# Picks turned as four float16 rows instead of three float32 rows in a vision tower with a product-key expert layer

## The chip, the cores and the metric

The kernel runs on one core of a Trainium2 chip. The metric is the device time of one execution in microseconds (us); the median of a few runs counts. The five engines named below are TensorE (PE, with its weight loads as PEld), VectorE (DVE), ScalarE (ACT), GpSimd (POOL) and SyncE (SP, which here issues DMAs only).

## The reference, cut to what matters

64 images become 64 x 36 = 2304 tokens of 256 numbers. A patch embedding is followed by a gated recurrent block with an MLP, and then by the layer in which the change lies: a product-key mixture of single-row experts. For every token and each of 8 heads:

```
sx, ix = top_k(sim[0], 8)            # 64 first keys
sy, iy = top_k(sim[1], 8)            # 64 second keys
all_scores  = sx[:, None] + sy[None, :]          # 64 pairs
all_indices = ix[:, None] * 64 + iy[None, :]
scores, pk  = top_k(all_scores, 8)
indices     = all_indices[pk]                     # 8 of 4096 experts
h   = gelu(x . down_embed[indices])
h   = softmax(scores) * h
out = sum over heads and picks of h * up_embed[indices]
```

So each token has 64 picks, each with a place among 4096 experts and a weight.

## The kernel before

The first 320 us or so compute the tokens, the recurrent block, and the folded weights of the similarity. The rest is a loop of 9 blocks, each of two tiles of 128 tokens (an even one, r = 0, and an odd one, r = 1). There is no gather. All 4096 down products of a block are computed densely (`down`, L1009, with a gelu on ScalarE, L785). The weights of the picks are spread into a dense 128 x 32 grid per token by a matmul of two one-hot matrices (`spread`, L1125), multiplied with the gelus (`products`, L1608, on VectorE), split in two float16 parts (L794 on ScalarE, L643 on GpSimd), and summed with the up table (`up`, L1138). An expert's number is so split into a place among 128 (`at_a`) and a place among 32 (`at_b`).

For each tile VectorE finds the top 8 of 16 key sets (`top_keys`: L1514, L1516, L1521, and L1524/L1525 that make float16 of the indices), the top 8 pairs (`top_pairs`, L1535 to L1558), and from these the two places of each pick (`experts`, L1565 to L1569), which go to `picks`. GpSimd makes the softmax: `exps_step` (L607, and L610, a power), then `weights` (L622 to L627), whose last instruction writes the weights into `picks`. A `link` in GpSimd's code makes each instruction wait for the one ahead of it.

`turn_picks` (TensorE, L1111) transposes the rows of `picks` into PSUM bank 6, which it shares with the similarities, so that picks lie along partitions. `picks` holds each row twice, so that both halves of the partitions get it. `copy_turned` (ScalarE, L758 and L763) copies them to `turned` as float16, each value twice in a row, and the weights once more in float32 to `turned_w`. `hots` (VectorE) makes the low part of the weight (L1579), the one-hots (L1593 for 32 places, L1594 for 128 places) and multiplies the small one with the high and the low part of the weight (L1598, L1599, twice each for half the picks); each L1599 releases two of the four pieces of `spread`.

The order is written out by hand on each engine (`block_of_two`). TensorE, block i: spread pieces of the even tile, each followed by part of the `up` of the odd tile of the block before, with the turn of the odd tile behind the second piece; the rest of that `up`, similarities, the `up` of the even tile; then the spread pieces of the odd tile among `down`, the rest of `down`, with the turn of the next even tile among it. VectorE: products of the even tile, top search and places of the next even tile, one-hots of the odd tile, products of the odd tile, top search and places of the next odd tile, one-hots of the next even tile. GpSimd: eight product rests (L643), softmax and weights of the next even tile; eight product rests, a feature split (L635, up to the seventh block), softmax and weights of the next odd tile.

The turn waits for the places (`s_ab`), the weights (`s_pk`), the release of the rows turned before (`s_vf`) and the bank (`bank6_free`):

```
pe.wait_ge(s_ab, 2 * i + r + 1)
pe.wait_ge(s_pk, 2 * i + r + 1)
pe.wait_ge(s_vf, 2 * i + r + 1)
bank6_free(2 * i + r, sim_halves)
for m in range(3):
    ins = nc.tensor.transpose(ps[:, 6, m * P:(m + 1) * P],
                              picks[:, r, m, :, :].rearrange("p a b -> p (a b)"), ident[:, :])
```

Of the kernel before, what the change touches and what calls it, by code (L numbers as in the profile page):

```python
# [6 lines left out]
ALU = mybir.AluOpType  # L7
# [84 lines left out]
def vit_tower_kernel(nc, t):  # L92
    ctx = ExitStack()
    with ctx:
# [10 lines left out]
        ident = sb("ident", [P, P])  # L105
        row_exp = sb("row_exp", [P, PICKS])
# [83 lines left out]
        turned_w = carve(PAIRS)  # L190
        at[0] += (PH * NKEYS // 2) - P // 2 - PAIRS
# [53 lines left out]
        iota_row = sb("iota_row", [P, EA], F16)  # L245
# [12 lines left out]
        picks = sb("picks", [P, 2, 3, 2, PICKS])  # L258
        turned = sb("turned", [P, 3, PAIRS, 2], F16)
        at_a, at_b, wt_hi = turned[:, 0], turned[:, 1], turned[:, 2]  # L260
        wt_lo = sb("wt_lo", [P, PAIRS, 2], F16)
# [66 lines left out]

        folded_bias = ps[:, 6:8, :].rearrange("p a b -> p (a b)")
# [71 lines left out]
        s_b6 = sem("turn_bank_free")  # L401
# [117 lines left out]
        def _(pool):  # L519
            chain = [0]  # L520

            def link(ins):
# [6 lines left out]
                               base=0, pattern=[[-1, P]], channel_multiplier=1).then_inc(s_const, 1)  # L529
            pool.memset(exps[:, :], 1.0)  # L530
# [5 lines left out]
            pool.iota(iota_row[:, :], pattern=[[1, EA]], base=0, channel_multiplier=0,  # L536
                      allow_small_or_imprecise_dtypes=True).then_inc(s_const, 1)

            pool.wait_ge(s_const, 5)
# [74 lines left out]
            def weights(T, r):  # L614
# [3 lines left out]
                if T > 1:  # L618
# [8 lines left out]
                pool.tensor_tensor(picks[:, r, 2, :, :].rearrange("p m (h k) -> p m h k", h=HEADS),  # L627
                                   e3.unsqueeze(1).to_broadcast([P, 2, HEADS, TOPK]),
                                   inv_z[:, :].unsqueeze(1).unsqueeze(3).to_broadcast([P, 2, HEADS, TOPK]),
                                   ALU.mult).then_inc(s_pk, 1)  # L630
# [37 lines left out]
        def _(act):  # L668
# [192 lines left out]
        def _(pe):  # L861
# [3 lines left out]
            pe.wait_ge(s_const, 5)  # L865
# [204 lines left out]
            def bank6_free(turns, sim_halves):  # L1070

                if turns:
                    pe.wait_ge(s_b6, 2 * turns)
# [31 lines left out]
            def turn_picks(i, r, sim_halves):  # L1105
# [106 lines left out]
        def _(dve):  # L1212
# [239 lines left out]
            dve.wait_ge(s_const, 5)  # L1452
# [52 lines left out]
            def top_keys(T, lk):  # L1505
# [18 lines left out]
                V.tensor_scalar(top_f[:, 0:HEADS, :], top_i[:, 0:HEADS, :], 2.0, None, ALU.mult)  # L1524
                V.tensor_copy(top_f[:, HEADS:PH, :], top_i[:, HEADS:PH, :])  # L1525
# [192 lines left out]
```

## Time and profile before

| what | value |
|---|---|
| median of 3 runs | 859.04 us (858.32 to 859.36) |
| the profiled execution | 862.45 us, span 860.5 us |
| PE busy | 787.5 us (92%) |
| DVE busy | 724.8 us (84%) |
| POOL busy | 541.2 us (63%) |
| ACT busy | 350.7 us (41%) |
| the turn's transposes, L1111 | 54, in 18 turns |

The span goes from the first to the last instruction of the profiled execution. Busy shares are means over the whole span; the loop has shares of its own. In a timeline each line is a start, a duration, the engine, the line of the kernel, the operation, what it writes from what it reads, and a count where several are merged; idle time ahead of it stands in brackets with what ended it.

### The profile page before, as it was taken

The numbers are of one execution on the slowest core, as the hardware profiler recorded it, in microseconds if no ns is written. First come the engines' busy times: TensorE is split into PE (matmuls) and PEld (weight loads), VectorE is DVE, ScalarE is ACT, GpSimd is POOL, SyncE is SP. The second block draws the span as 40 slices with busy tenths as digits, with TensorE's granted clock in tenths as the row PEclk, the third lists the DMA queues.
The fourth block names the chain that finished last, engine by engine and source line by source line (L and its number), as shares of the span: only waits on it lengthen the run. The fifth ranks groups of instructions, "written<-read, shape, count | busy, mean of one in ns | idle before, by whom it ended". The sixth has DMA issues, their size and how long they took to land.

```text
span 860.5 us, 23450 instructions
## 1 busy us (share of the span) xinstructions
PE 787.5 (92%) x9750; PEld 630.1 (73%) x9750; DVE 724.8 (84%) x2406; ACT 350.7 (41%) x571; POOL 541.2 (63%) x356
## 2 busy tenths in 40 slices
PE   7888999889998968875999999999999999999878
PEld 5655768747777846663887887888878878888767
DVE  3876796765898678999899999999999999999880
ACT  0374430364322224631356075363461752634530
POOL 0210521111422109899899899998998999989872
PEclk9999999999999979996999999999999999999999
DMA  8902004910011050000000000000000000000000
GB/s 344 364 8 99 19 37 190 352 52 1 18 39 55 2 207 13 3 2 13 26 4 15 26 3 15 27 13 19 12 14 26 3 14 27 14 14 3 14 15 14
DMA packets 14267, 45.97 MB, mean 53 GB/s; under 512 B 1872, under 2 KB 10704, under 8 KB 12624
## 3 DMA queue, kind: packets, MB, share of 16 engines
q1 hardware_dynamic: 13152, 44.05, 13.5%
q8 instruction: 77, 1.26, 0.6%
q10 hardware_dynamic: 1008, 0.42, 0.2%
q14 instruction: 30, 0.25, 0.1%
HBM read 33.19 MB, written 11.27 MB: 52 GB/s over the span
## 4 chain that ended last, share of the span: by engine, by line
PE 52%; DVE 39%; issue 4%; POOL 2%; ACT 2%; DMA 1%; DVEq 0%
PE ps L1138 21%; PE ps L1125 7%; PE ps L1009 6%; DVE arena L1594 5%; PE ps L958 5%; PE ps L938 4%; DVE top_i L1521 3%; PE ps L1095 3%; DVE arena L1326 3%; DVE arena L1307 2%; DVE top_v L1514 2%; DVE pick L1539 2%; DVE arena L1325 2%; DVE arena L1516 2%; PE ps L1038 2%
## 5 line engine op out<-in xcount | busy, mean ns | idle before, releaser
L1009 PE MATMUL ps<-arena 128*128 128x256 f16 x1728 | 201.2, 276 | 2.6 <-ACT arena L785 2.4
L1138 PE MATMUL ps<-arena 128*128 128x256 f16 x1728 | 200.5, 275 | 1.5 <-DVE arena L1617 1.5
L1009 PEld LDWEIGHTS ps<-arena 128*128 128x128 f16 x1728 | 168.7, 99 | 27.8 <-ACT arena L785 3.6
L1138 PEld LDWEIGHTS ps<-arena 128*128 128x128 f16 x1728 | 166.8, 98 | 26.1 <-issue 3.6
L610 POOL TENSOR_TENSOR exps<-row_exp,exps_in 128x56 f32<-128x56 f32 x18 | 166.9, 9274 | 1.4
L544 POOL TENSOR_TENSOR rstd<-var_eps,neg_half 128x3 f32<-128x3 f32 x24 | 23.0, 960 | 183.7 <-DVE var_eps L1301 183.5
L785 ACT ACTIVATE arena<-ps,act_scale 128x512 f32<-128x512 f32 x144 | 98.6, 686 | 82.9 <-PE ps L1009 81.8
L643 POOL TENSOR_TENSOR arena<-arena 128x512 f16<-128x512 f32 x96 | 130.4, 1394 | 0.5 <-ACT arena L794 0.5
L794 ACT ACTIVATE arena<-arena 128x512 f16<-128x512 f32 x96 | 68.9, 778 | 87.6 <-DVE arena L1608 87.2
L958 PE MATMUL ps<-arena 128*128 128x384 f16 x504 | 88.0, 334 | 9.7 <-DVE arena L1281 4.5
L1125 PEld LDWEIGHTS ps<-arena 64*128 64x128 f16 x4608 | 62.9, 93 | 36.1 <-DVE arena L1599 22.3
L1125 PE MATMUL ps<-arena 64*128 64x32 f16 x4608 | 70.3, 174 | 18.2 <-DVE arena L1599 16.0
L958 PEld LDWEIGHTS ps<-arena 128*128 128x128 f16 x504 | 49.7, 100 | 45.5 <-issue 6.1
L1594 DVE TENSOR_TENSOR arena<-iota_row,turned 128x8192 f16<-128x8192 f16 x18 | 80.6, 4478 | 0.6
L1608 DVE SCALAR_TENSOR_TENSOR arena<-arena,prod_scale,ps 128x512 f32<-128x512 f32 x96 | 67.3, 744 | 14.2 <-PE ps L1125 13.7
L974 PE MATMUL ps<-arena 128*128 128x256 f32 x288 | 64.3, 381 | 3.3 <-issue 1.9
L643 POOL TENSOR_TENSOR arena<-ring_more,arena 128x512 f16<-128x512 f32 x48 | 63.4, 1347 | 4.6 <-ACT arena L794 4.6
L773 ACT ACTIVATE arena<-ps,sim_out 128x512 f32<-128x512 f32 x36 | 24.7, 687 | 100.4 <-PE ps L1095 96.1
L974 PEld LDWEIGHTS ps<-arena 128*128 128x128 f32 x288 | 53.9, 190 | 11.7 <-issue 4.8
L938 PE MATMUL ps<-arena 128*128 128x256 f32 x216 | 52.2, 403 | 6.9 <-DVE arena L1338 3.6
L1521 DVE FIND_INDEX8 top_i<-top_v,arena 128x8 uint16<-128x64 f32 x288 | 56.2, 213 | 0.0
L1095 PE MATMUL ps<-w_sim,arena 128*128 128x512 f16 x216 | 55.1, 393 | 0.8 <-DVE arena L1491 0.8
(183 smaller groups left out, 1132.2 us busy)
## 6 DMA issues: line engine op xcount, KB each, us to landing
arena<-in_patches SPq DMA_DIRECT2D x4, 1152.0 KB, 12.6
arena<-in_up SPq DMA_DIRECT2D x1, 4096.0 KB, 26.7
up_parts_dram<-arena SPq DMA_DIRECT2D x1, 4096.0 KB, 11.2
arena<-in_down SPq DMA_DIRECT2D x1, 4096.0 KB, 13.9
arena<-up_parts_dram SPq DMA_DIRECT2D x1, 4096.0 KB, 12.3
arena<-in_patches SPq DMA_DIRECT2D x6, 384.0 KB, 12.3
resid_dram<-arena SPq DMA_DIRECT2D x6, 384.0 KB, 2.3
feat_dram<-arena SPq DMA_DIRECT2D x6, 384.0 KB, 2.8
```

The lines of the kernel that those rows point to most:

```text
L610: pool.tensor_tensor(exps[:, :].rearrange("p (h k) -> p h k", h=HEADS)[:, :, 1:TOPK], row_exp[:, 0:HEADS * (TOPK - 1)].rearrange("p (h k) ...
L643: pool.tensor_tensor(act_parts[:, par, :, at:at + 16, 1], ring_slot(i, r, ch), act_parts[:, par, :, at:at + 16, 0], ALU.subtract).then_inc ...
L785: nc.scalar.activation(acts[:, par, 2 * q:2 * q + 2, :], ps[:, q % 2, :].rearrange("p (b n) -> p b n", b=2), ACT.Gelu_apprx_tanh, scale=ac ...
L938: ins = nc.tensor.matmul(row_slot(j), patches[:, k, j, c, :], w_tok[:, c, :], start=(c == 0), stop=(c == KC - 1))
L958: ins = nc.tensor.matmul(out_slot(OUT_USE[kind, k] + n), w[:, v, c, n * P:(n + 1) * P], cols[:, n_c % 2, x, c * BLK:(c + 1) * BLK], start= ...
L974: ins = nc.tensor.matmul(row_slot(j), hidden[:, n, j * P:(j + 1) * P], w_mlp2[:, n, :], start=(n == 0), stop=(n == HC - 1))
L1009: ins = nc.tensor.matmul(ps[:, q % 2, b * GT:(b + 1) * GT], down_parts[:, 2 * q + b, w, c * EA:(c + 1) * EA], parts[:, x, c * GT:(c + 1) * ...
L1095: ins = nc.tensor.matmul(ps[:, 6, :], parts[:, x, c * GT + r * P:c * GT + (r + 1) * P], w_sim[:, w, c, n * 512:(n + 1) * 512], start=(m == ...
L1125: ins = nc.tensor.matmul(ps[:, 2 + u % 2 * 2 + m, p * EB:(p + 1) * EB], hot_a[p0:p0 + PAIRS, tt, :], part[p0:p0 + PAIRS, tt, :], start=(n ...
L1138: ins = nc.tensor.matmul(ps[:, 7, r * DIM:(r + 1) * DIM], act_parts[:, par, b, r * P:(r + 1) * P, x], up_parts[:, b, w, :], start=(b == 0 ...
L1521: ins = V.max_index(top_i[:, h, :], top_v[:, h, :], sims[:, h * NKEYS:(h + 1) * NKEYS])
L1594: V.tensor_tensor(pairwise(hot_a), places_row(EA), of_pick(at_a, EA), ALU.is_equal)
```

## The change

The float32 rows of `picks` become float16, and there are four: the two places and the two parts of the weight. GpSimd multiplies the weights out once (64 instead of 128 results), writes their float16 rounding as one row, twice, and the rest as another, twice. The turn is four float16 transposes with a float16 identity, which land in half the PSUM space. ScalarE copies all four rows in one instruction for each half of the partitions; the float32 copy, its semaphore `s_b6` and VectorE's subtraction for the low part go. VectorE writes the first place times 32, so that the doubling of the first index goes from `top_keys`, and the row of 128 numbers that it is compared with counts in steps of 32. Two constants are new at the start. The release `s_vf` moves from the subtraction to the one-hot of the first place.

```diff
-        picks = sb("picks", [P, 2, 3, 2, PICKS])
-        turned = sb("turned", [P, 3, PAIRS, 2], F16)
-        at_a, at_b, wt_hi = turned[:, 0], turned[:, 1], turned[:, 2]
-        wt_lo = sb("wt_lo", [P, PAIRS, 2], F16)
+        picks = sb("picks", [P, 2, 4, 2, PICKS], F16)
+        pick_w = sb("pick_w", [P, PICKS])
+        turned = sb("turned", [P, 4, PAIRS, 2], F16)
+        at_a, at_b, wt_hi, wt_lo = [turned[:, m] for m in range(4)]
+        turn_bank = ps[:, 6, 0:2 * P].bitcast(F16).rearrange("p (m n) -> p m n", m=4)
...
+            pool.tensor_copy(ident_h[:, :], ident[:, :]).then_inc(s_const, 1)
+            pool.iota(iota_a[:, :], pattern=[[EB, EA]], base=0, channel_multiplier=0,
...
-                pool.tensor_tensor(picks[:, r, 2, :, :].rearrange("p m (h k) -> p m h k", h=HEADS),
-                                   e3.unsqueeze(1).to_broadcast([P, 2, HEADS, TOPK]),
-                                   inv_z[:, :].unsqueeze(1).unsqueeze(3).to_broadcast([P, 2, HEADS, TOPK]),
-                                   ALU.mult).then_inc(s_pk, 1)
+                link(pool.tensor_tensor(pick_w[:, :].rearrange("p (h k) -> p h k", h=HEADS), e3,
+                                        inv_z[:, :].unsqueeze(2).to_broadcast([P, HEADS, TOPK]), ALU.mult))
+                w_2 = pick_w[:, :].unsqueeze(1).to_broadcast([P, 2, PICKS])
+                link(pool.tensor_copy(picks[:, r, 2, :, :], w_2))
+                pool.tensor_tensor(picks[:, r, 3, :, :], w_2, picks[:, r, 2, :, :], ALU.subtract).then_inc(s_pk, 1)
...
-                        ps[p0:p0 + PAIRS, 6, 0:3 * P].rearrange("p (c n) -> p c n", c=3)[:, :, p0:p0 + PAIRS]
-                        .unsqueeze(3).to_broadcast([PAIRS, 3, PAIRS, 2]),
+                        turn_bank[p0:p0 + PAIRS, :, p0:p0 + PAIRS].unsqueeze(3).to_broadcast([PAIRS, 4, PAIRS, 2]),
                         ACT.Copy).then_inc(s_tv, 1)
-                    nc.scalar.activation(turned_w[p0:p0 + PAIRS, :],
-                                         ps[p0:p0 + PAIRS, 6, 2 * P + p0:2 * P + p0 + PAIRS],
-                                         ACT.Copy).then_inc(s_b6, 1)
...
-                for m in range(3):
-                    ins = nc.tensor.transpose(ps[:, 6, m * P:(m + 1) * P],
-                                              picks[:, r, m, :, :].rearrange("p a b -> p (a b)"), ident[:, :])
+                for m in range(4):
+                    ins = nc.tensor.transpose(turn_bank[:, m, :],
+                                              picks[:, r, m, :, :].rearrange("p a b -> p (a b)"),
+                                              ident_h[:, :])
...
-                V.tensor_scalar(top_f[:, 0:HEADS, :], top_i[:, 0:HEADS, :], 2.0, None, ALU.mult)
-                V.tensor_copy(top_f[:, HEADS:PH, :], top_i[:, HEADS:PH, :])
+                V.tensor_copy(top_f[:, :, :], top_i[:, :, :])
...
-                twice_x, key_y = keys_xy[:, 0, :], keys_xy[:, 1, :]
-                lk(V.tensor_scalar(upper[:, :], key_y, float(EB), None, ALU.is_ge))
-                V.tensor_tensor(picks[:, r, 0, :, :], twice_x.unsqueeze(1).to_broadcast([P, 2, PICKS]),
-                                upper[:, :].unsqueeze(1).to_broadcast([P, 2, PICKS]), ALU.add) \
-                    .then_inc(s_simsf, 1)
-                V.scalar_tensor_tensor(out=picks[:, r, 1, :, :],
-                                       in0=upper[:, :].unsqueeze(1).to_broadcast([P, 2, PICKS]), scalar=-float(EB),
-                                       in1=key_y.unsqueeze(1).to_broadcast([P, 2, PICKS]),
-                                       op0=ALU.mult, op1=ALU.add).then_inc(s_ab, 1)
+                key_x, key_y = keys_xy[:, 0, :], keys_xy[:, 1, :]
+                lk(V.tensor_scalar(upper[:, :], key_y, float(EB), float(EB), ALU.is_ge, ALU.mult))
+                upper_2 = upper[:, :].unsqueeze(1).to_broadcast([P, 2, PICKS])
+                V.scalar_tensor_tensor(out=picks[:, r, 0, :, :], in0=key_x.unsqueeze(1).to_broadcast([P, 2, PICKS]),
+                                       scalar=2.0 * EB, in1=upper_2, op0=ALU.mult, op1=ALU.add).then_inc(s_simsf, 1)
+                V.tensor_tensor(picks[:, r, 1, :, :], key_y.unsqueeze(1).to_broadcast([P, 2, PICKS]), upper_2,
+                                ALU.subtract).then_inc(s_ab, 1)
...
-                dve.wait_ge(s_b6, 2 * T + 2)
-                V.tensor_tensor(wt_lo[:, :, :], turned_w.unsqueeze(2).to_broadcast([P, PAIRS, 2]),
-                                wt_hi, ALU.subtract).then_inc(s_vf, 1)
...
-                V.tensor_tensor(pairwise(hot_a), places_row(EA), of_pick(at_a, EA), ALU.is_equal)
+                V.tensor_tensor(pairwise(hot_a), places_row(iota_a, EA), of_pick(at_a, EA), ALU.is_equal) \
+                    .then_inc(s_vf, 1)
```

## Rows read from the trace of the kernel before

**Rows 1.** Windows view, 500 to 550 us: length, busy PE PEld DVE ACT POOL, clock, DMA.

```profile
500.00:550.00 50.00, 49.72 (x654) 41.08 (x647) 47.89 (x197) 23.29 (x40) 45.67 (x26) 1.00 0.06 18
```

**Rows 2.** Chain that ended last, one block's length: start, duration, what.

```profile
579.72 0.70 DVE arena L1599
580.47 0.97 PE ps L1125 x64
...
638.01 0.96 PE ps L1125 x64
```

**Rows 3.** Timeline of TensorE in the same block.

```profile
580.47 0.97 PE L1125 MATMUL ps<-arena 64*128 64x32 f16 x64 [0.55 <-DVE arena L1599]
...
583.85 0.52 PE L1111 MATMUL ps<-ident,picks 128*128 128x128 f32 x3
...
591.66 5.40 PE L1138 MATMUL ps<-arena 128*128 128x256 f16 x48
```

**Rows 4.** Timeline of GpSimd in the same block.

```profile
565.14 1.16 POOL L635 TENSOR_TENSOR arena<-feat,arena 128x512 f16<-128x512 f32 x1
...
577.36 1.78 POOL L622 TENSOR_TENSOR exps_in<-exps 128x32 f32<-128x32 f32 x1
...
581.20 2.07 POOL L626 TENSOR_TENSOR inv_z<-norm_z,neg_one 128x8 f32<-128x8 f32 x1
583.35 0.41 POOL L627 TENSOR_TENSOR picks<-exps,inv_z 128x128 f32<-128x128 f32 x1
583.71 2.53 POOL L643 TENSOR_TENSOR arena<-ring_more,arena 128x512 f16<-128x512 f32 x2
```

**Rows 5.** Timeline of VectorE in the same block.

```profile
560.99 1.82 DVE L1516 TENSOR_TENSOR arena<-top_v 128x512 f32<-128x512 f32 x1
...
565.96 0.38 DVE L1524 TENSOR_SCALAR top_f<-top_i 128x64 f16<-128x64 uint16 x1
566.26 0.17 DVE L1525 CAST top_f<-top_i 128x64 f16<-128x64 uint16 x1
566.34 1.10 DVE L1535 MAX8 score<-arena 128x8 f32<-128x64 f32 x8
...
572.34 0.29 DVE L1566 TENSOR_TENSOR picks<-keys_xy,upper 128x128 f32<-128x128 f16 x1
572.55 0.28 DVE L1569 SCALAR_TENSOR_TENSOR picks<-upper,keys_xy 128x128 f32<-128x128 f16 x1
...
573.15 0.28 DVE L1579 TENSOR_TENSOR wt_lo<-arena,turned 128x128 f16<-128x128 f32 x1
573.35 1.22 DVE L1593 TENSOR_TENSOR arena<-iota_row,turned 128x2048 f16<-128x2048 f16 x1
574.60 4.42 DVE L1594 TENSOR_TENSOR arena<-iota_row,turned 128x8192 f16<-128x8192 f16 x1
...
590.45 1.29 DVE L1516 TENSOR_TENSOR arena<-top_v 128x512 f32<-128x512 f32 x1
```

**Rows 6.** Groups of GpSimd by form: count | busy us, mean ns | idle before.

```profile
L607 POOL TENSOR_TENSOR exps_in<-score 128x56 f32<-128x56 f32 x18 | 5.0, 280 | 62.5 <-DVE spare L1218 62.5
...
L528 POOL TENSOR_SCALAR_AFFINE_SELECT ident<-ident 128x128 f32<-128x128 f32 x1 | 0.3, 294 | 0.2 <-POOL ident L527 0.2
```

**Rows 7.** Single lines, all instances: duration in ns, min/median/max.

```profile
L622 POOL TENSOR_TENSOR exps_in<-exps x18: 427/1661/1790, 332.3 to 807.4; 128x32 f32<-128x32 f32 x18
...
L623 POOL TENSOR_TENSOR exps_in<-exps_in x18: 216/543/545, 332.8 to 809.2; 128x16 f32<-128x16 f32 x18
...
L1516 DVE TENSOR_TENSOR arena<-top_v x18: 691/1306/1822, 317.3 to 791.2; 128x512 f32<-128x512 f32 x18
```

**Rows 8.** Timelines at the start and the end of the loop.

```profile
353.11 0.52 PE L1111 MATMUL ps<-ident,picks 128*128 128x128 f32 x3 [0.52 <-issue]
...
391.32 1.19 DVE L1525 CAST top_f<-top_i 128x64 f16<-128x64 uint16 x1
...
814.84 0.57 PE L1111 MATMUL ps<-ident,picks 128*128 128x128 f32 x3
```

More of the change, by code:

```diff
@@ L105, in vit_tower_kernel @@
         ident = sb("ident", [P, P])
+        ident_h = sb("ident_h", [P, P], F16)
         row_exp = sb("row_exp", [P, PICKS])
@@ L189, in vit_tower_kernel @@
         part_ones = carve(P, dt=BF16)
-        turned_w = carve(PAIRS)
-        at[0] += (PH * NKEYS // 2) - P // 2 - PAIRS
+        at[0] += (PH * NKEYS // 2) - P // 2
         feat_first = arena[:, at[0]:at[0] + DC * GT].bitcast(F16).rearrange("p (h n) -> p h n", h=2)
@@ L244, in vit_tower_kernel @@
         flat_w = sb("flat_w", [P, P])
-        iota_row = sb("iota_row", [P, EA], F16)
+        iota_row = sb("iota_row", [P, EB], F16)
+        iota_a = sb("iota_a", [P, EA], F16)
         top_v = sb("top_v", [P, PH, TOPK])
@@ L400, in vit_tower_kernel @@
         s_simsf = sem("sims_in_sbuf_free")
-        s_b6 = sem("turn_bank_free")
         s_ones = sem("selector_ready")
@@ L529, in _ @@
                                base=0, pattern=[[-1, P]], channel_multiplier=1).then_inc(s_const, 1)
+            pool.wait_ge(s_const, 1)
+            pool.tensor_copy(ident_h[:, :], ident[:, :]).then_inc(s_const, 1)
             pool.memset(exps[:, :], 1.0)
@@ L535, in _ @@
                       allow_small_or_imprecise_dtypes=True).then_inc(s_const, 1)
-            pool.iota(iota_row[:, :], pattern=[[1, EA]], base=0, channel_multiplier=0,
+            pool.iota(iota_a[:, :], pattern=[[EB, EA]], base=0, channel_multiplier=0,
                       allow_small_or_imprecise_dtypes=True).then_inc(s_const, 1)
-            pool.wait_ge(s_const, 5)
+            pool.iota(iota_row[:, :], pattern=[[1, EB]], base=0, channel_multiplier=0,
+                      allow_small_or_imprecise_dtypes=True).then_inc(s_const, 1)
+            pool.wait_ge(s_const, 7)
             def rstd_step(n):
@@ L864, in _ @@
             pe.sem_inc(s_outf, OB)
-            pe.wait_ge(s_const, 5)
+            pe.wait_ge(s_const, 7)
             pe.wait_ge(s_dve, 1)
@@ L1072, in bank6_free @@
                 if turns:
-                    pe.wait_ge(s_b6, 2 * turns)
+                    pe.wait_ge(s_tv, 2 * turns)
                 if sim_halves:
@@ L1450, in _ @@
             V.tensor_scalar(q_vare[:, :], q_var[:, :], EPS, None, ALU.add).then_inc(s_b, 1)
-            dve.wait_ge(s_const, 5)
+            dve.wait_ge(s_const, 7)
             dve.wait_ge(s_bpool, 1)
@@ L1586, in of_pick, with places_row @@
                     return v.unsqueeze(2).to_broadcast([P, PAIRS, n // 2, 2])
-                def places_row(n):
-                    return iota_row[:, 0:n].rearrange("p (n j) -> p n j", j=2).unsqueeze(1) \
+                def places_row(row, n):
+                    return row[:, :].rearrange("p (n j) -> p n j", j=2).unsqueeze(1) \
                         .to_broadcast([P, PAIRS, n // 2, 2])
                 b_hi, b_lo = pairwise(hot_b_hi), pairwise(hot_b_lo)
-                lk(V.tensor_tensor(b_lo, places_row(EB), of_pick(at_b, EB), ALU.is_equal))
-                V.tensor_tensor(pairwise(hot_a), places_row(EA), of_pick(at_a, EA), ALU.is_equal)
-                wt_2, wt_2lo = of_pick(wt_hi, EB), of_pick(wt_lo[:, :, :], EB)
+                lk(V.tensor_tensor(b_lo, places_row(iota_row, EB), of_pick(at_b, EB), ALU.is_equal))
+                V.tensor_tensor(pairwise(hot_a), places_row(iota_a, EA), of_pick(at_a, EA), ALU.is_equal) \
+                    .then_inc(s_vf, 1)
+                wt_2, wt_2lo = of_pick(wt_hi, EB), of_pick(wt_lo, EB)
                 for p0 in range(0, PAIRS, PAIRS // 2):
```

## The prediction

> **What bounds the kernel now.** I read the table of windows first, then the chain that ended last, then the timelines of one block, and last the single groups that set the prices. From 400 us on the kernel is a loop over blocks of two tiles. In it TensorE is busy 49.72 us of 50, VectorE 47.89, GpSimd 45.67 and ScalarE 23.29 [rows 1]: three engines are nearly full, so a busy share decides nothing, and what waits for what has to be followed. The chain goes from the one-hots of the even tile on VectorE (the first L1599) to the first spread on TensorE, and back to the same place 57.54 us later [rows 2]. TensorE waits there 0.55 us for L1599. Then it runs without a gap through the turn of the odd tile (L1111, at 583.85, 0.52 us for three transposes) [rows 3], the sums and the next spreads, whose last product lets VectorE begin the next tile's top-8 search.
>
> The row that matters most lies off that chain. GpSimd's pick weights (L627), which the odd turn needs, end at 583.35 + 0.41 = 583.76, and the turn starts at 583.85 [rows 3, 4]: GpSimd has 0.09 us to spare. The six turns from 468 us to 757 us stand alike.
>
> GpSimd's end hangs on VectorE in its turn. L622 starts at 577.36 and ends at 579.14, 0.12 us after VectorE's L1594 ends (574.60 + 4.42) [rows 4, 5]. Its shortest instance took 0.427 us, its median 1.661 [rows 7], so it is held until L1594 is through. The Trainium skill, GPSIMD Engine Reference, section Key points, says that GpSimd shares its SBUF interfaces with VectorE and contends with VectorE instructions that have two SBUF inputs; the trace agrees. So whatever shortens VectorE's way to the end of L1594 shortens both ways to the turn alike, and what GpSimd does behind L626 is added to one of them only.
>
> **The change part by part.**
>
> GpSimd, each tile: L627 (128 results, 0.41 us) becomes a multiply of 64 results, a copy to float16 and a subtraction, linked by two waits. The multiply: L607 has 56 results in 0.28 us [rows 6], so 0.29. The copy is not in the trace: between 0.20 (an estimate: L623, 16 results, takes 0.216 when free [rows 7]) and L627's 0.41; I take 0.30, after L528, one input and 128 elements in 0.29 [rows 6]. The subtraction: L635 does the same kinds at 512 elements in 1.16 [rows 4], and the line from L607 to it gives 0.42 at 128. A link costs 0.08 (L626 ends at 583.27, L627 starts at 583.35). Sum: 0.29 + 0.30 + 0.42 + 2 x 0.08 - 0.41 = **0.76 us later**; bounds 0.66 (0.20 for the copy) and 0.98 (each at 0.41). At the odd turn 0.09 is spare, so TensorE, all its spreads and sums behind it, stalls **0.67**. Queued behind it on GpSimd are the product rests L643 and the feature split L635, all 0.76 later; the sums that read L643's results start some 4 us after the last of them. The even turn has 11 us to spare.
>
> TensorE: four float16 transposes of 128 columns for three float32 ones. Float16 matmuls of 256 columns follow each other at 5.40/48 = 0.11 us [rows 3], so 0.055 each for 128: 0.22, with a start-up 0.25, against 0.52. That is **-0.27** (bounds: -0.30, and +0.17 if each keeps the float32 pace of 0.17).
>
> VectorE, each tile: the low part of the weight (L1579, from 573.15 to 573.35) goes: -0.20. Two conversions become one: -0.08 (L1525 alone took 0.08 from start to next start [rows 5]; bounds 0 and -0.2). Of the two places (L1566, L1569, 0.21 from start to start) one is now a float16 subtraction: -0.07 (bounds 0 and -0.12). Together **-0.35**, bounds -0.2 and -0.5.
>
> At nothing: ScalarE copies 512 elements in one piece where it copied 384 and 64; the odd turn's copies lie behind 583.85, and VectorE uses them only behind 590.45 [rows 3, 5]. The two new constants come before the loop, where TensorE waits for the first loads. The release of the turned rows moves behind the one-hot of the first place, but the next turn stands behind a spread that needs that one-hot anyway. Uncovered, each would cost its 0.2 to 0.3 us.
>
> One held block: 0.67 - 0.27 - 0.35 = **+0.05**. Six of them: +0.3. In the start, the first turn is held too (TensorE stood 0.52 us at 353.11 [rows 8]): 0.76 - 0.35 - 0.27, about +0.16; then the two tiles of the first block give -0.35 each, and the turn at 411 us, where GpSimd is early, -0.3: -0.84. At the end the turn at 814.84 [rows 8] is again not held: -0.35 - 0.3, and the last tile's L1579 -0.2: -0.85. **Sum without meetings: 0.3 - 0.84 - 0.85 = -1.4 us.**
>
> **The meetings of VectorE and GpSimd** change this. L1516 needs 0.69 us when nothing holds it [rows 7] and took 1.82 in the second half of a block and 1.29 in the first [rows 5]: it waited 1.13 and 0.60 for the running L643, of which one lasts 1.25 (two in 2.53) [rows 4]. Let GpSimd come x later against VectorE: the wait grows by x, or, past 1.25, falls by 1.25 - x, as the L643 before is then the one that it meets. First half: x is 0.09 + 0.27 = 0.36, the wait 0.96, +0.36. Second half: x is 0.36 - 0.35 + 0.76 = 0.77, the wait 0.65, -0.48. The single conversion is then ready at 565.48; L635 now starts at 565.14 + 0.77 = 565.91, so it gets in before it and the next search starts at 565.99 in place of 566.34: -0.35. A held block: -0.35 - 0.27 + 0.67 - 0.27 = -0.22, five of them -1.1; one (x only 0.26, no step back) +0.4. In the first block L1525 lost 1.1 us behind an L635 [rows 8]; at the new meeting it doesn't, and L1516 gains 0.5: -2.4 for the start. End: -1.35. **Sum with meetings: -4.45.** Since they hang on tenths of a microsecond I take the middle of -1.4 and -4.45: **-2.9 us**. The profiled execution took 862.45 us (span 860.5), 3.4 above the median of 859.04; on that it gives 859.5, and on the median **856.1**.
>
> **The rivals.**
>
> *GpSimd costs more (slower).* Without meetings the time is 6 x (d - 0.71) - 1.7 for a GpSimd delay of d, so from d = 0.99 on nothing is won. If the three instructions are held as L623 is (0.54, against 0.22 free [rows 7]), d = 3 x 0.54 + 0.16 - 0.41 = 1.37: +2.3, **861.3**. Against it: L627 stands at the same place and was never held; VectorE's products there have only one SBUF input. Chance 0.12. The Trainium skill, GPSIMD Engine Reference, section Engine selection, speaks against the move as such: elementwise work on two inputs is about twice as slow on GpSimd. The rows say the same, 0.42 against L1579's 0.20.
>
> *The conversion lands behind L635 (slower).* Then the search starts at 567.15, +0.8 in place of -0.35: five blocks at +0.93, start -0.7, +0.4, end -1.35: +3.0, **862**. For it: L1525 at 391.32; against: L1524 just before it got in. Chance 0.05.
>
> *The four turns don't overlap (slower).* At 0.27 each, 1.09 us, +0.57 in place of -0.27: 0.84 on nine turns, -1.4 + 7.6, **865**. Against it: three of that length fit into 0.52. Chance 0.03. The Trainium skill, TensorE: Matmul & The Clock Gate, section PE-mode transpose, has about 275 ns for such a transpose within a kernel, which would stand for this if it were a pace; the trace shows it as a latency.
>
> *No visible change.* Prices hold and the meetings give nothing on balance: -1.4, **857.6**. Chance 0.25.
>
> *The turn isn't held (faster).* If GpSimd's delay shrinks under what is spare, each block gains all of 0.62: 6 x -0.62 - 1.7 = -5.4, **853.6**. Against it: d would have to be under 0.09, or L622 freed earlier. Chance 0.10.
>
> **How the numbers follow.** My forecast, 854 to 857.3, has 0.45. What a measurement can tell from no change is 0.2%, 1.7 us. Faster: 0.45 + 0.10 = 0.55. Same: 0.25. Slower: 0.12 + 0.05 + 0.03 = 0.20. The range takes in the unheld turn below and the costly GpSimd above, with the smaller bounds of the sum: 852.6 to 861.3; the conversion behind L635 and the serial turns stay out.
>
> **What would show it.** Right: TensorE idle some 0.6 us ahead of the odd turn, released by GpSimd; the four transposes in about 0.25; the three GpSimd instructions in about 1.17 with links; L622 still ending with L1594; L1516 in the second half near 1.35. Wrong: a turn that starts as soon as the spread ahead of it ends, new instructions on GpSimd of 0.5 and more, or a conversion of 1 us. What would upset the number most are the meetings.

## The result and the profile after

The changed kernel takes 862.85 us (median of 6 runs, 860.71 to 864.0), the kernel before 859.2 on the same chip (6 runs, 858.32 to 860.76): ratio 1.0033, 95% interval 1.002 to 1.0047. It is slower by 3.65 us, 0.3%, where the prediction took 0.2% as the least that a measurement can tell. The forecast was 856.1 in 852.6 to 861.3. The profiled execution took 862.40 us, span 860.6.

In the changed file the spread is L1128, the turn (the transposes of `picks`) L1113, `up` L1141, `down` L1011; VectorE's one-hots are L1590 and L1591, their weighting L1596 and L1597, the pair sum L1519, the cast L1527, the pair search L1537, the output L1615; GpSimd's rests are L649, the feature split L641, the weights L627 to L636.

I read the same views as before. First GpSimd in the block of [rows 4] (timeline), with what each new instruction took over all instances (single lines; ns, min/median/max, first and last start):

```profile
564.80 1.17 POOL L641 TENSOR_TENSOR arena<-feat,arena 128x512 f16<-128x512 f32 x1
...
575.85 1.51 POOL L627 TENSOR_TENSOR exps_in<-exps 128x32 f32<-128x32 f32 x1
...
579.43 2.07 POOL L631 TENSOR_TENSOR inv_z<-norm_z,neg_one 128x8 f32<-128x8 f32 x1
581.58 0.29 POOL L632 TENSOR_TENSOR pick_w<-exps,inv_z 128x64 f32<-128x64 f32 x1
581.94 0.29 POOL L635 CAST picks<-pick_w 128x128 f16<-128x128 f32 x1
582.31 0.43 POOL L636 TENSOR_TENSOR picks<-pick_w,picks 128x128 f16<-128x128 f32 x1
582.70 2.53 POOL L649 TENSOR_TENSOR arena<-ring_more,arena 128x512 f16<-128x512 f32 x2
...
L632 POOL TENSOR_TENSOR pick_w<-exps,inv_z x18: 295/296/298, 335.6 to 813.2; 128x64 f32<-128x64 f32 x18
...
L635 POOL CAST picks<-pick_w x18: 291/292/293, 336.0 to 813.5; 128x128 f16<-128x128 f32 x18
...
L636 POOL TENSOR_TENSOR picks<-pick_w,picks x18: 428/430/434, 336.3 to 813.9; 128x128 f16<-128x128 f32 x18
```

0.296 + 0.292 + 0.430 + 2 x 0.08 - 0.41 = 0.77 us, against 0.76 forecast. L627 ends at 577.36, 0.10 behind VectorE's L1591 (below), as forecast. Now TensorE, to be held against [rows 3] (timeline):

```profile
582.84 0.38 PE L1113 MATMUL ps<-ident_h,picks 128*128 128x128 f16 x4 [0.52 <-issue]
583.16 0.99 PE L1128 MATMUL ps<-arena 64*128 64x32 f16 x64
584.08 0.83 PE L1141 MATMUL ps<-arena 128*128 128x256 f16 x6
584.84 0.97 PE L1128 MATMUL ps<-arena 64*128 64x32 f16 x64
585.74 0.28 PE L1141 MATMUL ps<-arena 128*128 128x256 f16 x1
586.71 3.34 PE L1141 MATMUL ps<-arena 128*128 128x256 f16 x29 [0.69 <-issue]
```

The spread behind the turn started, before the change:

```profile
584.30 0.97 PE L1125 MATMUL ps<-arena 64*128 64x32 f16 x64
```

The turn starts 0.10 us behind the end of L636 (582.31 + 0.43): it is held by GpSimd as forecast, though the view says "issue". The second gap was in nobody's account: after one of the 30 matmuls that follow the spread, TensorE stands 0.69 us with nothing to wait for that the profile shows. Such gaps stand at 413.64, 500.52, 586.71, 673.23, 759.85 and 786.35, 3.0 us together, about every third half block. VectorE, against [rows 5] (timeline):

```profile
560.17 1.07 DVE L1519 TENSOR_TENSOR arena<-top_v 128x512 f32<-128x512 f32 x1
...
564.40 0.52 DVE L1527 CAST top_f<-top_i 128x128 f16<-128x128 uint16 x1
...
572.83 4.43 DVE L1591 TENSOR_TENSOR arena<-iota_a,turned 128x8192 f16<-128x8192 f16 x1
```

The pair sum of the second half meets less of GpSimd (1.07 for 1.82), and the single cast starts 0.40 ahead of the feature split, as forecast. The windows view shows 500 to 550 us as full as in [rows 1]:

```profile
500.00:550.00 50.00, 49.51 (x649) 41.04 (x648) 47.44 (x194) 22.52 (x35) 46.61 (x30) 1.00 0.06 18
```

To see where the time went I cut the span at the one-hot of 128 places (L1594 before, L1591 after), which starts once a tile. These are its 18 instances (single lines) before, after, and in the run e12_after_shift64_free below:

```profile
L1594 DVE TENSOR_TENSOR arena<-iota_row,turned x18: 4424/4425/5386, 343.9 to 822.4; 128x8192 f16<-128x8192 f16 x18
```

```profile
L1591 DVE TENSOR_TENSOR arena<-iota_a,turned x18: 4424/4426/5384, 343.6 to 820.4; 128x8192 f16<-128x8192 f16 x18
```

```profile
L1595 DVE TENSOR_TENSOR arena<-iota_a,turned x18: 4424/4425/5387, 341.3 to 814.4; 128x8192 f16<-128x8192 f16 x18
```

From their starts in the timelines (us; "end" is the span, read to 0.1 us, less the last start):

| | before | after | e12 |
|---|---|---|---|
| blocks 1 and 2 | 115.62 | 114.64 | 113.48 |
| blocks 3 to 8 | 345.13 | 346.16 | 343.63 |
| even to odd tile of block 9 | 17.80 | 16.00 | 15.99 |
| loop, sum | 478.55 | 476.80 | 473.10 |
| end | 38.09 | 40.17 | 40.49 |

After less before: -0.98 + 1.03 - 1.80 + 2.08 = +0.3 us, of the 3.65 that were timed. The profiled execution of the kernel before took 862.45 us, 3.25 above its median, that of the changed kernel 0.45 below its own; the run e7_before_end below shows where up to 2.3 us of this lie. Blocks 3 to 8 take 57.34 to 57.57 each before. After, they take 57.27 to 57.29 or, with a gap at L1141, 58.49 to 58.55; the gaps of 0.49 and 0.19 at L1011 (500.52 and 673.23) lengthen no block. What lies ahead of the loop can't be compared: in two profiled executions of the changed kernel the first one-hot started at 343.63 and at 340.92 us, in two of the kernel before at 343.86 and 342.52.

The end gives back what the loop gained. GpSimd and VectorE there, before and then after (timelines):

```profile
818.70 10.23 POOL L643 TENSOR_TENSOR arena<-arena 128x512 f16<-128x512 f32 x4
...
820.07 2.31 DVE L1593 TENSOR_TENSOR arena<-iota_row,turned 128x2048 f16<-128x2048 f16 x1
822.41 5.39 DVE L1594 TENSOR_TENSOR arena<-iota_row,turned 128x8192 f16<-128x8192 f16 x1
827.72 1.76 DVE L1598 TENSOR_TENSOR arena<-arena,turned 128x1024 f16<-128x1024 f16 x1
829.51 0.69 DVE L1599 TENSOR_TENSOR arena<-arena,wt_lo 128x1024 f16<-128x1024 f16 x1
...
831.45 0.48 DVE L1617 SCALAR_TENSOR_TENSOR arena<-ps,out_scale,arena 128x256 f32<-128x256 f32 x1
```

```profile
819.25 11.07 POOL L649 TENSOR_TENSOR arena<-arena 128x512 f16<-128x512 f32 x4
...
820.43 5.38 DVE L1591 TENSOR_TENSOR arena<-iota_a,turned 128x8192 f16<-128x8192 f16 x1
825.74 1.76 DVE L1596 TENSOR_TENSOR arena<-arena,turned 128x1024 f16<-128x1024 f16 x1
827.53 1.65 DVE L1597 TENSOR_TENSOR arena<-arena,turned 128x1024 f16<-128x1024 f16 x1
829.11 1.77 DVE L1596 TENSOR_TENSOR arena<-arena,turned 128x1024 f16<-128x1024 f16 x1
...
831.51 0.48 DVE L1615 SCALAR_TENSOR_TENSOR arena<-ps,out_scale,arena 128x256 f32<-128x256 f32 x1
```

Unmet, L1596 takes 0.74 and L1597 0.69 us. After the change VectorE starts L1591 1.98 us earlier and the four rests start 0.55 later, so two more of the instructions behind it meet a running rest (one of GpSimd's products, L649) and lose 1 us each (1.65 and 1.77). The last output before the end starts at 831.51 in place of 831.45.

### The profile page after: what moved, and what is told of

The parts are those of the page before. It is cut to its first block, busy times and chain, and to the rows that moved or that the text cites. A ratio compares the mean times of both kernels' runs of the same rounds, so it can differ in the third digit from the quotient of the medians.

```text
span 860.6 us, 23434 instructions
## 1 busy us (share of the span) xinstructions
PE 785.4 (91%) x9768; PEld 628.1 (73%) x9768; DVE 719.0 (84%) x2370; ACT 351.1 (41%) x535; POOL 549.3 (64%) x394
## 3 DMA queue, kind: packets, MB, share of 16 engines
q8 instruction: 77, 1.26, 0.6%
## 4 chain that ended last, share of the span: by engine, by line
PE 62%; DVE 27%; POOL 5%; issue 4%; ACT 2%; DMA 1%; DVEq 0%; POOLq 0%
PE ps L1141 20%; PE ps L1011 15%; PE ps L1128 7%; PE ps L960 5%; PE ps L1097 4%; PE ps L940 4%; DVE arena L1591 3%; DVE arena L1329 3%; DVE arena L1310 2%; DVE top_i L1524 2%; DVE arena L1328 2%; PE ps L1040 2%; DVE stats L1298 1%; DVE row_max L1405 1%; POOL rstd L549 1%
## 5 line engine op out<-in xcount | busy, mean ns | idle before, releaser
L1011 PE MATMUL ps<-arena 128*128 128x256 f16 x1728 | 202.3, 277 | 2.5 <-ACT arena L787 1.8
L1141 PE MATMUL ps<-arena 128*128 128x256 f16 x1728 | 200.0, 274 | 4.6 <-DVE arena L1615 2.5
L1011 PEld LDWEIGHTS ps<-arena 128*128 128x128 f16 x1728 | 168.8, 99 | 28.2 <-ACT arena L787 3.0
L1141 PEld LDWEIGHTS ps<-arena 128*128 128x128 f16 x1728 | 166.3, 98 | 29.5 <-issue 6.9
L649 POOL TENSOR_TENSOR arena<-arena 128x512 f16<-128x512 f32 x96 | 131.9, 1410 | 0.1
L1128 PEld LDWEIGHTS ps<-arena 64*128 64x128 f16 x4608 | 63.1, 94 | 29.8 <-DVE arena L1597 16.1
L1128 PE MATMUL ps<-arena 64*128 64x32 f16 x4608 | 70.3, 175 | 13.4 <-DVE arena L1597 11.9
L1591 DVE TENSOR_TENSOR arena<-iota_a,turned 128x8192 f16<-128x8192 f16 x18 | 80.6, 4478 | 0.6
L649 POOL TENSOR_TENSOR arena<-ring_more,arena 128x512 f16<-128x512 f32 x48 | 62.6, 1329 | 3.2 <-ACT arena L796 3.2
```

Source lines behind the costliest of these rows:

```text
L649: pool.tensor_tensor(act_parts[:, par, :, at:at + 16, 1], ring_slot(i, r, ch), act_parts[:, par, :, at:at + 16, 0], ALU.subtract).then_inc ...
L1011: ins = nc.tensor.matmul(ps[:, q % 2, b * GT:(b + 1) * GT], down_parts[:, 2 * q + b, w, c * EA:(c + 1) * EA], parts[:, x, c * GT:(c + 1) * ...
L1128: ins = nc.tensor.matmul(ps[:, 2 + u % 2 * 2 + m, p * EB:(p + 1) * EB], hot_a[p0:p0 + PAIRS, tt, :], part[p0:p0 + PAIRS, tt, :], start=(n ...
L1141: ins = nc.tensor.matmul(ps[:, 7, r * DIM:(r + 1) * DIM], act_parts[:, par, b, r * P:(r + 1) * P, x], up_parts[:, b, w, :], start=(b == 0 ...
L1591: V.tensor_tensor(pairwise(hot_a), places_row(iota_a, EA), of_pick(at_a, EA), ALU.is_equal) \
```

## The experiments

Ratios are to the kernel before on the same chip, with 95% intervals; "loop" and "end" are cut as above.

**Each kernel once more.** No edit.

> The kernel before, unchanged, for a second trace of it. The profiled execution of before took 862.45 us, 3.3 above the median of its timed ones (859.2), so its trace may not be of a typical execution. If meetings of VectorE and GpSimd move by themselves from execution to execution, the times spread over some 2 us and the waits of the array sum of the pairs (1.82, 1.60, 1.67 us in the first trace) come out otherwise here. If an execution repeats itself, the block takes 57.5 us again and the odd turn starts within 0.1 us of the end of GpSimd's pick weights.

> The changed kernel, unchanged, for a second trace. Theory 1, GpSimd holds the odd turn: TensorE stands 0.5 to 0.8 us ahead of most odd turns here too, and the time is 1.002 to 1.005 of before. Theory 2, the difference is made of chance meetings: the stalls ahead of the turn are there but other waits of the same size come and go between the two traces, and the ratio lies nearer to 1 than in the first measurement.

Before: 860.43 us, 0.9981 (0.9965 to 0.9996), loop 478.52. After: 863.17, 1.0017 (1.0 to 1.0034), loop 478.45, end 41.13. The same kernel can differ by 0.2% from itself, so the change costs 0.2 to 0.3%, give or take that. The second trace of the changed kernel starts its loop 2.7 us earlier and has the gaps at the same places of the work again (411.28, 498.00, 584.52, 671.91, 758.82 and 785.33); four of its blocks take 58.45 to 58.83.

**The odd turn one spread later.**

```diff
-                    if u == 1:
+                    if u == 2:
                         turn_picks(i, 1, 4 * i + (6 if more else 4))
...
-                product_parts(i, par, 0, 0, 4)
+                product_parts(i, par, 0, 0, 6)
                 copy_turned(2 * i + 1)
-                product_parts(i, par, 0, 4, 8)
+                product_parts(i, par, 0, 6, 8)
```

> The changed kernel with the odd turn behind the third spread piece in place of the second, and its copy on ScalarE two product parts later. That gives GpSimd 1.66 us more. Theory 1 (GpSimd's later weights hold TensorE at the odd turn): no stall ahead of the turn, six times about 0.6 us less, so 858 to 859 by the stall alone against 862.9 of the changed kernel, and down to 855 if VectorE's savings come through as well. Theory 2 (meetings and chance): the time stays at 861 to 863, since the stall only comes back as another wait.

860.15 us, 0.9971 (0.9956 to 0.9986). No turn waits for GpSimd any more, the loop is 474.72, but the end is 41.50, and gaps of up to 1.28 us are left, most of them at the same places. The held turn is part of the loss, not all of it.

**GpSimd without the low part.** One multiply writes the float16 weight; the low part of the weight is left out (its row is zero).

```diff
+            link(pool.memset(picks[:, :, 3], 0.0))
...
-                link(pool.tensor_tensor(pick_w...))
-                link(pool.tensor_copy(picks[:, r, 2, :, :], w_2))
-                pool.tensor_tensor(picks[:, r, 3, :, :], ...)
+                pool.tensor_tensor(picks[:, r, 2, :, :]..., ALU.mult).then_inc(s_pk, 1)
```

> The changed kernel without the low part of the weight: GpSimd writes the float16 weight in one multiplication, as the kernel before did in float32, and the fourth row stays zero (this part of the computation is left out). GpSimd is then as early as before. Theory 1: the odd turn isn't held, the time falls to 853 to 857. Theory 2: 860 or more, since neither the turn nor GpSimd set the difference.

857.47 us, 0.9941 (0.992 to 0.9962). Blocks without a gap take 56.86 to 56.95, 0.65 below before: the 0.62 that the prediction gave for an unheld turn. Yet single gaps at L1141 were longer still (1.24 us at 584.9, 1.47 at 756.9).

**GpSimd's delay alone, in the kernel before.** A copy and a subtraction whose results nobody reads, ahead of L627.

```diff
+                link(pool.tensor_copy(idle_rows[:, 0], e_2))
+                link(pool.tensor_tensor(idle_rows[:, 1], e_2, idle_rows[:, 0], ALU.subtract))
```

> The kernel before with two more GpSimd instructions ahead of the pick weights, a copy to float16 and a subtraction of the same sizes as in the change, whose results nobody reads: 0.88 us more on GpSimd for each tile. Theory 1 (the odd turn is held by GpSimd): TensorE stands about 0.8 us ahead of six odd turns, and the stretch from the first 128-place one-hot of the loop to the last grows from 478.5 by 3 to 5 us; the time is 863 to 866 where before is 859 to 862. Theory 2 (meetings alone decide): the stretch moves by less than 1.5 us either way.

867.66 us, 1.0096 (1.0081 to 1.0112). The turn waits 0.81 to 0.87 us (timeline, the block of [rows 3]):

```profile
583.21 0.52 PE L1115 MATMUL ps<-ident,picks 128*128 128x128 f32 x3 [0.86 <-issue]
```

Blocks go from 57.55 to 58.15, the loop to 483.64. The turn is held for about as long as the prediction's rule says; the loop grew by 5.1 us and the time by 7.7, somewhat more than the 3 to 5 and 863 to 866 that were expected.

**The end in another order**, on the changed kernel, on the kernel before, and with the later turn: the last rests wait for the last one-hots, and the last block's even sums come behind its spreads.

```diff
+                    if (i, r) == (NBLK - 1, 0) and ch == 4:
+                        pool.wait_ge(s_oh, 4 * NBLK)
...
-                    if not more:
-                        up(i, par, 0, u, u + 1)
-                    elif i:
+                    if more and i:
...
-                    up(i, par, 0, 4, EB)
+                    up(i, par, 0, 0, EB)
```

> The changed kernel with the new order at the end alone. Theory A: from the last 128-place one-hot to the end about 38 us in place of 40.2 and 41.1, the loop ahead of it as in the changed kernel; some 2 to 3 us less than the changed kernel. Theory B: no less than the changed kernel, at 862 to 863.

> The kernel before with the new order at the end alone. Theory A: it has four meetings too, of which the two or three behind the held rests go: 1 to 2 us less than before. Theory B: no less than before.

> The changed kernel with the odd turn behind the third spread piece, and a new order at the end: the last four product rests of the last even tile wait until the last one-hots are done, and the sums of that tile come behind all its spread pieces. Theory A (the changed kernel loses at the end, because GpSimd's rests, later by 0.8 us, meet VectorE's last one-hots, earlier by 1 us, five or six times at 1.07 us instead of four): the stretch from the start of the last 128-place one-hot to the end of the span shrinks from 40 to 41 us to about 38, and the time is 855 to 857. Theory B (the end is bound by the last sums on TensorE however the one-hots come): that stretch stays at 40 us or grows, and the time stays at 860.

Changed kernel (e6_end_only): 859.68 us, 0.9995 (0.9982 to 1.0008), end 37.99 in place of 40.17. With the later turn: 857.21, 0.9965 (0.9952 to 0.9977), end 38.40. The timeline of the first shows why:

```profile
819.51 4.42 DVE L1591 TENSOR_TENSOR arena<-iota_a,turned 128x8192 f16<-128x8192 f16 x1
823.86 0.68 DVE L1596 TENSOR_TENSOR arena<-arena,turned 128x1024 f16<-128x1024 f16 x1
...
826.67 5.00 POOL L651 TENSOR_TENSOR arena<-arena 128x512 f16<-128x512 f32 x4 [8.27 <-DVE arena L1597]
```

With GpSimd out of the way L1591 takes 4.42, not 5.38, and L1596 0.68, not 1.76. The meetings at the end are the changed kernel's loss there: 2.2 us by the trace. The edit also moves sums on TensorE; that the meetings and not these give the 2.2 us is read from the timeline and was not tried by itself.

Kernel before (e7_before_end): 859.42, 0.9992 (0.9984 to 1.0001), where 1 to 2 us less was expected. Its even-to-odd part fell from 17.80 to 16.39, and its end grew from 38.09 to 39.08. Its loop is 474.92 in place of 478.55, and 2.3 us of that lie where nothing was edited: blocks 1 and 2 take 113.32, against 115.62 and 115.61 in the two traces without an edit. The cast of [rows 8] that took 1.19 us there takes 0.17 here:

```profile
390.94 0.17 DVE L1525 CAST top_f<-top_i 128x64 f16<-128x64 uint16 x1
```

And in block 2 the first spread starts at a granted clock of 0.50 (1.2 GHz), after TensorE has stood 5.27 us in the kernel before and 4.21 here. At 410 to 412 us the first still has 0.50, the second 1.00 (2.4 GHz) (windows view, the kernel before, then this run):

```profile
410.00:412.00 2.00, 2.00 (x15) 1.36 (x16) 1.39 (x2) 1.23 (x2) 2.00 (x2) 0.50 0.04 8
```

```profile
410.00:412.00 2.00, 2.00 (x112) 1.71 (x105) 1.41 (x2) 1.95 (x7) 2.00 (x2) 1.00 0.00 0
```

Each is worth about 1 us: 1.19 less 0.17, and from the first spread of block 2 to its third 5.37 us in place of 4.42. So blocks 1 and 2 of the same kernel can differ by 2.3 us between two executions.

**Where TensorE's program is cut.** The gaps outside the turns were still open. The DMA view lists a queue for instructions (whole span of the changed kernel):

```profile
q8 instruction: 77, 1.26, 0.6%
```

1.26 MB in 77 packets is 16.4 KB each, one for about 254 of TensorE's 19536 matmuls and weight loads; that this queue carries TensorE's program is inferred from that. Cut into windows of 0.1 us the view shows one at 584.3, while the windows around it are empty; 58% of 16 engines for 0.1 us is 0.93 us:

```profile
q8 instruction: 1, 0.02, 58.0%
```

The gap of that block ended at 586.71, 2.4 us behind this packet's start. All the gaps of over 0.15 us outside the turns behind 360 us for which the view says "issue", in every kernel above, ended 2.2 to 3.0 us behind the start of such a packet and 1.0 to 1.7 ahead of the next. Most packets leave no gap: 60 lie between 343 and 820 us in the changed kernel, and six gaps. To move the cuts without touching the work I put waits that are already fulfilled (two make one instruction) ahead of TensorE's first matmul:

```diff
             pe.wait_ge(s_const, 7)
+            for _ in range(256):
+                pe.wait_ge(s_const, 7)
```

> The changed kernel with 128 more instructions in TensorE's program (256 further waits on a constant semaphore that is already there, two to an instruction), all of them ahead of its first matmul, where TensorE waits for data; nothing else is changed. The traces of the changed kernel show TensorE idle for 0.2 to 0.97 us with nothing to wait for at L1141, L1011 and L1128 (after: 413.6, 500.5, 586.7, 673.2, 759.9, 786.4, together 3.0 us), each time 2.4 to 3.0 us behind the start of a packet of the DMA queue for instructions (q8: 77 packets, 1.26 MB), and every third half block. Theory C (TensorE waits there for its own program: a packet ends inside a dense stretch of short instructions): with the packets' bounds moved by half a packet the gaps go from these places; gone altogether the loop is 2 to 3 us shorter, 473.8 to 474.8 in place of 476.8 us, and the time about 0.3% less than the changed kernel's 862.9; if other half blocks are hit instead the places change and the time does not. Theory D (something in the order of the work, such as a wait that the profile does not show): the gaps stay at the same places of the work, L1141 in blocks 2, 5 and 8 and L1011 between, with the same 3 us, and the loop is 476.8 to 478.5 us.

> The same with 64 more instructions (128 further waits) ahead of TensorE's first matmul. Theory C: the gaps move to other places of the work or go; how much of the 3.0 us is left says how wide the bad place is. Theory D: the gaps stay where they are, with 3 us in all.

> The kernel before with 24 more instructions (48 further waits) ahead of TensorE's first matmul, about as many as the change has added to TensorE's program by the middle of the loop (4 a block: two more transposes, each a load and a matmul); nothing of the change itself. Theory C, if the change's own instructions brought the bounds to a bad place: gaps like those of the changed kernel, 0.2 to 1 us at L1138 or L1009 (two lines further down in this file) in every third half block, 2 to 3 us in all, and a loop of 480 to 481.5 us in place of 478.5. If it was the changed work's timing that brought them out, or by Theory D: no such gaps beyond the 0.16 to 0.5 us of before, loop 478.5 and time as before within 0.2%.

With 128 more: 870.57 us, 1.0123 (1.0107 to 1.0138), but most of that is the waits, which here did not fit into idle time: the first matmul starts at 16.40 in place of 2.51 us, the first one-hot at 351.4. The loop is 477.36, and its gaps have moved, from mainly L1141 and L1011 to the inside of a spread, in other half blocks (timeline):

```profile
709.02 0.71 PE L1130 MATMUL ps<-arena 64*128 64x32 f16 x43
710.50 0.44 PE L1130 MATMUL ps<-arena 64*128 64x32 f16 x21 [0.77 <-issue]
```

With 64 more: 859.94 us, 1.0008 (0.9993 to 1.0022), loop 473.00, each block from the second on 57.24 to 57.27, with three gaps of 0.56, 0.24 and 0.20 left outside the turns.

The kernel before with 24 more: 861.0 us, 1.0018 (1.0006 to 1.003). It now has the gaps of the changed kernel, at 411.9, 499.3, 586.0, 672.5 and 759.1, 3.6 us together; in one place (timeline, here and without the shift):

```profile
496.91 0.96 PE L1127 MATMUL ps<-arena 64*128 64x32 f16 x64
499.33 2.89 PE L1011 MATMUL ps<-arena 128*128 128x256 f16 x25 [1.45 <-issue]
```

```profile
499.15 0.96 PE L1125 MATMUL ps<-arena 64*128 64x32 f16 x64
500.05 4.17 PE L1009 MATMUL ps<-arena 128*128 128x256 f16 x36
```

So the gaps go with the place of the instructions, not with the work of the change: Theory C of the expectations, by which TensorE waits for its own program.

The size seems missed: the loop is 478.36, not 480 to 481.5. But the 478.5 that it was held against has the cast of 1.19 us in block 1, and this trace has one of 0.17, as e7_before_end has. Against that run blocks 1 to 8 take 114.60 + 345.99 in place of 113.32 + 345.21: +2.1 us.

What a single gap costs hangs on the meeting behind it. In the changed kernel the gap of 0.69 makes the next products 0.7 us late, and the pair sum behind them then waits for the next of GpSimd's rests: 1.73 us in place of 1.04 in e12_after_shift64_free below, at the same place of block 5 (VectorE's timelines):

```profile
618.19 1.73 DVE L1519 TENSOR_TENSOR arena<-top_v 128x512 f32<-128x512 f32 x1
```

```profile
613.99 1.04 DVE L1523 TENSOR_TENSOR arena<-top_v 128x512 f32<-128x512 f32 x1
```

0.7 and 0.7 less 0.1 at the cast are the 1.3 by which that block is longer. In the kernel before with 24 more, the two pair sums behind the gap of 1.45 wait less, 0.88 in place of 1.30 and 1.35 in place of 1.82, and the block grows by 0.5 alone.

**The shift at no cost**: 25 of the 64 instructions at the start, 39 where TensorE waits 4.63 us ahead of the loop; on the changed kernel, and on the one with the later turn and the other end.

```diff
             pe.wait_ge(s_const, 7)
+            for _ in range(50):
+                pe.wait_ge(s_const, 7)
...
             sim(0, feat_first, 0, 0, bias_first=False)
+            for _ in range(78):
+                pe.wait_ge(s_const, 7)
```

> The changed kernel with the same 64 further instructions as in the run before, but 25 of them ahead of the first matmul and 39 between the first two products of the similarities, where the trace of the changed kernel shows TensorE waiting 4.63 us for VectorE's L1498 (307.7 to 312.3): at 0.11 us for one (7.0 us for 64, first matmul at 9.52 in place of 2.51 us) they fit into the waits there. Theory C: the loop is as in that run, 473.0 us in place of 476.8 to 478.5, without a gap of over 0.6 us outside the turns; the end stays at 40 to 41 us; the time is 2 to 4 us below the changed kernel's, 858.5 to 861, or 0.998 to 1.001 of the kernel before: the change itself is then worth about nothing, since what its loop gains, 5 us, is lost at the end (2 us) and in VectorE's and GpSimd's other meetings. If the change's loss were in its work and not in the place of its program, the ratio would stay at 1.002 to 1.003.

> The changed kernel with the odd turn one spread later, the end put in another order, and the 64 further instructions placed as in the other run of this call. If the three costs are separate, as Theory C and the trace of the two edits without the shift say (loop 476.7 with 3.3 us of gaps, end 38.4): loop 473 to 474 us, end 38 to 38.5, time 853 to 855, a ratio of 0.992 to 0.995. If the gaps are hidden behind another wait, the ratio stays at the 0.9965 of the two edits alone.

Changed kernel (e12_after_shift64_free): 856.73 us against 861.28, 0.9948 (0.993 to 0.9967), loop 473.10, end 40.49, no gap outside the turns in the loop (timeline, the block of the 0.69):

```profile
579.35 0.38 PE L1115 MATMUL ps<-ident_h,picks 128*128 128x128 f16 x4 [0.61 <-issue]
579.66 0.96 PE L1130 MATMUL ps<-arena 64*128 64x32 f16 x64
580.56 0.83 PE L1143 MATMUL ps<-arena 128*128 128x256 f16 x6
581.32 0.96 PE L1130 MATMUL ps<-arena 64*128 64x32 f16 x64
582.22 3.45 PE L1143 MATMUL ps<-arena 128*128 128x256 f16 x30
```

That is better than expected: I had taken the change by itself to be worth nothing. Of the 4.55 us loop and end hold 3.05 (table); the rest lies ahead of the loop, where traces of one kernel differ by as much. All three edits: 850.51 us, 0.9881 (0.9861 to 0.99), loop 469.51, end 38.83, no turn held. It is faster than the expected 0.992 to 0.995, and its loop is 3.5 us or more below the expected 473 to 474.

## Why the prediction was wrong

**GpSimd's 0.76 and the held turn: right.** 0.77 measured. The odd turn waited 0.52 to 0.76 in most blocks, none or 0.27 in two, 0.37 to 0.63 in the six held blocks of e12, against 0.67. The run with GpSimd's delay alone and the one without the low part show it as cause: +0.6 a block, and -0.4 against the changed kernel's blocks without a gap (57.28 to 56.9).

**The turn's -0.27: mis-sized.** From start to the next spread's start it went from 0.45 (583.85 to 584.30) to 0.32 us (582.84 to 583.16), -0.13. I had set a pace (0.25 for four) against a duration (0.52), whose end overlaps the next instruction; the four took 0.38 as a duration, and not about 0.25. The four transposes do overlap, as forecast.

**The meetings: right in sum for a block, not shown for the start.** A block was forecast at -0.22 and is -0.28 where no gap stands in it; blocks 3 to 8 together take 345.13 to 345.21 in three traces without the change and 343.57 and 343.63 in two with the change and the shift by 64. The single meetings were smaller than forecast: the pair sum takes 0.93 to 1.18 in the second half of these blocks of e12 (forecast 1.34) and 1.42 to 1.44 in the first (1.65). For the start -2.4 was forecast and -2.14 is seen in e12: the cast that had lost 1.1 us behind L635 [rows 8] no longer does. But the kernel before gains 2.30 at the same place by itself in e7_before_end, by the same cast and by TensorE's clock, which the prediction did not have. So this agreement is luck as far as the runs show. In the changed kernel as it stands only -0.98 of it is left, as block 2 has a gap. In the prediction's sum for the start 0.76 - 0.35 - 0.27 is 0.14, not 0.16, which changes nothing.

**"End: -1.35": wrong.** The even-to-odd part gained 1.80, but the end lost 2.08: +0.28 (e12: +0.59). I counted what VectorE and GpSimd shift in the last block, and not that their meetings, priced for the pair sum, come in the last one-hots too. There VectorE, being earlier, met more of the running rests. e6_end_only takes the meetings away and gets 2.2 us back.

**The missing term: TensorE's own program.** This is the step that failed: the prediction added up what engines do and wait for each other, and put at nothing, without saying so, what TensorE's longer program costs by where it is cut. None of the steps, and none of the rivals, had it. Against e12, the changed kernel's loop and end are 476.80 + 40.17 - 473.10 - 40.49 = 3.4 us longer (some 6 in its second trace), though the two differ in nothing but 64 instructions ahead of the loop. These are the gaps and the meetings that they cause. How many instructions TensorE's program holds, and that the change adds 36 to it (18 transposes, each with its load), I never looked at.

Without these 3.4 us, e12's trace stands to that of before as -2.14 - 1.50 - 1.81 + 2.40 = -3.05, where -2.9 was forecast. That is largely luck: the end was off by 1.9, the six held blocks together gave -1.5 for the -0.7 of the text, and the -2.14 of the start can be had without the change. With the start of e7_before_end the sum would be -0.75; and with the 3.4 us on top the changed kernel would be some 2.6 us slower, near the 3.65 that were timed.

That the place of the cuts is the cause of the gaps is shown: shifts alone moved them, took them away and gave them to the kernel before, and a repetition without a shift left them where they were. That waiting for the packet itself is what stops TensorE is inferred from the 2.2 to 3.0 us that all of them have. Whether the 0.5% of e12 holds against a kernel before whose cuts were also tried out is open: only one place was tried for it, a worse one.

## What to carry to other kernels

Before a difference of half a per cent is put down to an edit, look for idle time of an engine that waits for nothing, in places that the edit doesn't touch; if it stands at a fixed distance behind the instruction queue's packets, shift the program by some fulfilled waits in idle time and time both kernels again. Before a stretch is compared between two traces, look at whether the same kernel repeats it: here the first two blocks differed by 2.3 us with no edit in them. A meeting of two engines that is priced in the loop has to be followed to the end of the program as well, where an engine that comes earlier can meet more. The price of GpSimd's moved work, read from its neighbours, was good to 0.01 us; a pipelined engine's gain is to be read from start to start.

## What the hardware showed unexpectedly

TensorE's program comes in packets of 16.4 KB all through the execution (77 of them), and in stretches of 64-matmul spreads two packets lie 3.4 us apart (411.3 and 414.7). There TensorE stood 0.2 to 1.5 us at some of them, and not at others as close (554.5 and 557.8 in the kernel before). The Trainium skill, Runtime: NRT & Kernel Launch, section Instruction fetch mechanics, describes 16 KiB blocks of 256 instructions that the sequencer fetches itself, and calls the cost of crossing a boundary mostly hidden. The block size agrees with the DMA view; the cost here was 3.4 us of 860 (some 6 in the second trace), by where the cuts fell.

A fulfilled wait is not free: 64 such instructions took 7.0 us (first matmul at 9.52 for 2.51), 0.11 each.
